# One gather in 144 moved from GpSimd to single-row copies of the sync engine, in a two-layer graph network kernel

## The chip, the cores and the metric

The kernel runs on one core of one Trainium2 chip. The metric is the device time of one execution in microseconds (us). A profiled execution also has a span, from its first to its last instruction.

## The reference

Two graph layers over 3125 nodes of 160 floats (64 scalars, 32 vectors of 3) and 103125 edges sorted by destination. Each layer does, in float32:

```
h = linear(x) * node_attr                  # 160 floats a node
w = silu(edge_features @ w1) @ w2          # 224 or 192 weights an edge
m = products of w, h[src] and edge_attr    # the gather: one row of h an edge
agg = segment_sum(m, dst)
x = layernorm(x + outputs of agg and x)
```

Layer 0 has 64 edge features and layer 1 has 10. `h[src]` is a random row for each edge, so in each layer 103125 rows of 640 B are fetched.

## The kernel before

A layer is a loop of 101 iterations (`n_iter`) of 1024 edges. An iteration i has four groups q = 0 to 3 of 256 edges, and a group has two halves h of 128 edges, one edge a partition. The engines run their own instruction streams and meet at semaphores:

- GpSimd (`edge_gathers`): for each group q it waits until the products of group q of iteration i-1 are made (`hold(pool, e.prod, i * Q + q - Q + 1)`), since they read the same `rows[:, q]`. Then it issues two indirect DMAs, 128 rows each, from `h_dram[l]` into `rows[:, q, h]`. A layer has 806 of them (the last iteration has 3 groups).
- The sync engine (SP, `edge_loads`, `body(i)`) does in this order: wait until the tensor engine has taken the features of iteration i-1 (`e.mixed`), load the features of i into the one buffer `edge_in` (one DMA of 256 KB in layer 0, two of 20 KB in layer 1), wait until all rows of iteration i-1 have landed (`e.rows`), load the row numbers of i+1. So the features of i+1 are issued only after the wait for the rows of i-1 has ended. A wait is a `hold`, which also counts a semaphore.
- The tensor engine (PE), iteration i: `radial(i,0)`, `block_placed`, `radial(i,1)`, `mix(i+1)`, `block_sums`, `radial(i,2)`, `block_placed`, `radial(i,3)`, `block_sums`. `mix(i+1)` (L670; in layer 1 L672 and L673) reads `edge_in`. `radial` (L698; in layer 1 L702) makes the edge weights of a group and waits for the products of two groups earlier. `block_sums` is L708, `block_placed` is L717.
- ScalarE makes silu of what `mix` wrote (L576) and evicts sums (L583).
- VectorE (DVE) makes the products of a group when its rows have landed and its weights are there (L1007, L1011), and between them the one-hot tables and the addition into the accumulator (L1024), whose offset it reads by a register load (L1020).

Layer 0 also carries node work for 23 of the 25 node tiles between the groups, with one store a tile by SP (`store1`). Between the layers SP stores the rows of layer 1 (L1281: 23 stores with a register in the address; L1284) after it has loaded one register (`value_load`, L1276).

Of the kernel before, what the change touches and what calls it, by code (L numbers as in the profile page):

```python
# [21 lines left out]
I32 = mybir.dt.int32  # L22
# [3 lines left out]
P = 128  # L26
TILE = 128
GROUP = 2 * TILE
Q = 4
# [7 lines left out]
D = S + 3 * V  # L37
# [62 lines left out]
    return -(-n_nodes // (NB * P)) | 1  # L100


def node_iterations(n_nodes, n_edges, n_iter, n_rows):


    at = []
    for t in range(n_rows):
        edges_before = -(-(t + 1) * P * n_edges // n_nodes) + BLOCK
        i = max(2, 1 + -(-edges_before // ITER), at[-1] + 4 if at else 2)
        if i + 3 > n_iter - 1:  # L110
            break
        at.append(i)
    return at


def gnn_kernel(nc, ins, out, n_nodes, n_edges):
# [10 lines left out]
    early = len(node_at)  # L127
    n_late = n_rows - early
    ahead_blocks = n_pairs - 3
    ahead = int(n_late > 0 and BLOCK * ahead_blocks >= -(-(early + 1) * P * n_edges // n_nodes) + BLOCK)  # L130
    n_prod = n_iter * Q - Q + last_q

    def groups(i):
        return range(last_q if isinstance(i, int) and i == n_iter - 1 else Q)
# [9 lines left out]
    with ExitStack() as ctx:  # L144
        def sb(name, shape, dt=F32):
            return ctx.enter_context(nc.sbuf_tensor(name, shape, dt))

        def sem(name):
            return ctx.enter_context(nc.semaphore(name))
# [24 lines left out]

        prod = sb("prod", [P, Q, 2, L0.pn])
        rows = sb("rows", [P, Q, 2, D])
        hot = sb("hot", [P, 2, 4, SUB])
        whot = sb("whot", [P, 2, 4, SUB, 4])
        sel = sb("sel", [P, 2, WIN, 4])
# [37 lines left out]
        def rows_of(t):  # L217
            return min(P, max(WIN, -(-(n_nodes - t * P) // WIN) * WIN))

        def own_cell(t):  # L220
            a = tile_of(t, L0)
            return Cell(a, gate_in[:, t] if t < early else a[:, 192:288],
                        a[0:96, 448:704].rearrange("p (m n) -> p m n", m=2), a[:, 0:D], rows_of(t))
# [65 lines left out]

        near_ready = sem("near_ready")  # L290
        cells_cleared = sem("cells_cleared")
        n1_tile = sem("n1_tile")
        n1_xrow = sem("n1_xrow")
        n1_scaled = sem("n1_scaled")
# [52 lines left out]
        def looped2(eng, count, body):  # L347

            body(0, 0)
            if count > 3:  # L350
                with eng.Fori(1, count - 3, 2) as i:
                    body(i, 1)
                    body(i + 1, 0)
            body(count - 2, 1)
            body(count - 1, 0)

        def nodes_at(i, offset):

            return node_at.index(i - offset) if i - offset in node_at else None
# [102 lines left out]
        def step_rows(dram):  # L462

            return dram.rearrange("(j t p) c -> j p t c", t=NB, p=P)
# [17 lines left out]
        class Edge:  # L482
            def __init__(self, n):
                self.loaded = sem(f"e{n}_loaded")
                self.mixed = sem(f"e{n}_mixed")
                self.hidden = sem(f"e{n}_hidden")
                self.weights = sem(f"e{n}_weights")
                self.index = [sem(f"e{n}_index{p}") for p in range(2)]
                self.rows = [sem(f"e{n}_rows{q}") for q in range(Q)]
                self.hot = sem(f"e{n}_hot")  # L490
                self.whot = sem(f"e{n}_whot")
                self.prod = sem(f"e{n}_prod")
                self.sel = sem(f"e{n}_sel")
                self.zsum = sem(f"e{n}_zsum")
                self.gsum = sem(f"e{n}_gsum")
                self.part = sem(f"e{n}_part")
                self.gpart = sem(f"e{n}_gpart")
                self.agg = sem(f"e{n}_agg")
                self.added = sem(f"e{n}_added")
                self.window = sem(f"e{n}_window")  # L500

        edge = [Edge(0), Edge(1)]
# [2 lines left out]
        def edge_loads(sp, l, part):  # L505
            e = edge[l]

            def nodes(i, par):

                sp.dma_start(idx[:, par], at(ins["src"], i)).then_inc(e.index[par], 16)  # L510

            def features(i):
                s = at(edge_feats[l], i)
                if l == 0:
                    sp.dma_start(edge_in[:, 0:512], s).then_inc(e.loaded, 16)
                else:
                    sp.dma_start(edge_in[0:10, 0:512], s[0]).then_inc(e.loaded, 16)
                    sp.dma_start(edge_in[32:42, 0:512], s[1]).then_inc(e.loaded, 16)

            def body(i, par):  # L520

                hold(sp, e.mixed, i)
                features(i)
                for q in range(Q):
                    hold(sp, e.rows[q], 32 * i)
                nodes(i + 1, par)

            def store1(t):
                hold(sp, n1_out, t + 1)
                sp.dma_start(h_dram[1][t * P:t * P + P], loop_cell(t).h).then_inc(n1_stored[t % 2], 16)  # L530

            if part == 0:
                nodes(0, 0)
                nodes(1, 1)
                features(0)
                return
            if l == 0:
                for i in range(1, n_iter - 1):
                    body(i, (i + 1) % 2)
                    if nodes_at(i, 6) is not None:  # L540
                        store1(nodes_at(i, 6))
            else:
                body(1, 0)
                with sp.Fori(2, n_iter - 2, 2) as i:
                    body(i, 1)
                    body(i + 1, 0)
            hold(sp, e.mixed, n_iter - 1)
            features(n_iter - 1)
            if l == 0:
                for t in range(early):  # L550
                    if node_at[t] + 6 >= n_iter - 1:
                        store1(t)

        def edge_gathers(pool, l):
            e = edge[l]

            def body(i, par):
                hold(pool, e.index[par], 8 * i + 16 - 8 * par)
                for q in groups(i):
                    hold(pool, e.prod, i * Q + q - Q + 1)  # L560
                    for h in range(2):
                        pool.indirect_dma_start(  # L562
                            out=rows[:, q, h], out_offset=None, in_=h_dram[l][0:n_nodes],
                            in_offset=bass.IndirectOffsetOnAxis(ap=idx[:, par, 2 * q + h:2 * q + h + 1], axis=0),
                        ).then_inc(e.rows[q], 16)

            looped2(pool, n_iter, body)

        def edge_silu(act, l, layer):
            e = edge[l]  # L570
# [673 lines left out]
        def _(sp):  # L1244
# [16 lines left out]
            for j in range(n_steps):  # L1261
                hold(sp, n0_out, j + 1)
                sp.dma_start(step_rows(h_dram[0])[j], h0_slots[j]).then_inc(n0_stored, 16)
            edge_loads(sp, 0, 1)

            sp.wait_ge(r1_cleared, 1)
# [15 lines left out]
            for t in range(early, n_rows):  # L1282
                hold(sp, n1_out_act, t - early + 1)
                sp.dma_start(h_dram[1][t * P:t * P + rows_of(t)], own_cell(t).h).then_inc(late_stored, 16)  # L1284
            edge_loads(sp, 1, 1)

            def store2(tiles):
# [304 lines left out]
```

## Time and profile before

| | us |
|---|---|
| median of 3 runs | 2109.53 |
| lowest, highest | 2107.34, 2118.55 |
| the profiled execution | 2115.47 |
| its span | 2113.7 |
| GpSimd, TensorE, VectorE busy in the span | 1534.3, 1889.0, 1383.4 |

A busy time is a sum of instruction durations. A TensorE busy time is modelled for pipelined matmuls, and says less of what is left than its waits do. Rows of SP show the time to issue a DMA, not its transfer.

### The profile page before, as it was taken

To read this page: it belongs to the slowest core of one execution; us is meant where nothing else is said; L and a number is where in the kernel's file an instruction comes from. 1 tells how busy PE (TensorE), PEld (TensorE's weight loads), DVE (VectorE), ACT (ScalarE), POOL (GpSimd) and SP (SyncE) were. 2 spreads that over 40 slices of the span, in tenths; PEclk is the share of its full clock that TensorE was granted. 3 is DMA by queue.
4 is the path that set the end of the run, shared out by engine and by line. 5 is a ranking of instruction groups with operands and counts; after the bars stand their busy time and mean duration, and the time that the engine had idled before them with its cause. 6 is when DMAs were issued, how large, how long until landed. Compare 5 with 4: busy or idle time off the path is not lost.

```text
span 2113.7 us, 43018 instructions
## 1 busy us (share of the span) xinstructions
PE 1889.0 (89%) x11181; PEld 1155.7 (55%) x11181; DVE 1383.4 (65%) x4732; ACT 609.6 (29%) x1405; POOL 1534.3 (73%) x1646
## 2 busy tenths in 40 slices
PE   6888899889889988998979999999999989999897
PEld 4444455555445445544545565566566656656565
DVE  6677777777777777777735555556556565556555
ACT  5133333333333333333322222222222222222222
POOL 2777777777777777777647777777777777777775
PEclk9999999999999999999978889879888898889888
DMA  6333333333333333333322222222222222222223
GB/s 183 92 92 95 98 93 94 97 96 93 95 98 93 94 95 98 91 95 93 84 78 70 72 70 70 70 66 71 72 70 70 71 71 70 71 70 68 70 71 84
DMA packets 141855, 179.46 MB, mean 85 GB/s; under 512 B 60517, under 2 KB 99941, under 8 KB 141450
## 3 DMA queue, kind: packets, MB, share of 16 engines
q0 software_dynamic: 77376, 132.16, 25.6%
q1 hardware_dynamic: 63162, 41.80, 7.1%
q10 hardware_dynamic: 1168, 3.64, 0.5%
q8 instruction: 79, 1.29, 0.3%
q14 instruction: 70, 0.57, 0.1%
HBM read 169.39 MB, written 7.95 MB: 84 GB/s over the span
## 4 chain that ended last, share of the span: by engine, by line
issue 22%; DMA 17%; POOL 17%; PE 16%; DVE 13%; SPq 1%; DVEq 1%; POOLq 1%; ACT 0%; ACTq 0%
POOL rows L562 17%; DMA rows<-h_rows,idx 16%; DVE prod L1011 7%; PE ps L702 3%; DVE prod L1007 3%; PE ps L708 3%; PE ps L717 2%; PE ps L672 1%; PE ps L698 1%; DMA edge_in<-in_edge 1%; PE ps L670 1%; PE ps L893 1%; PE ps L897 1%; DVEq L1020 1%; SPq L1281 0%
## 5 line engine op out<-in xcount | busy, mean ns | idle before, releaser
L562 POOL DMA_INDIRECT rows<-h_rows,idx x1612 | 1528.0, 948 | 564.0 <-issue 451.0
L576 ACT ACTIVATE hidden<-ps 128x128 f32<-128x128 f32 (+1 forms) x808 | 244.6, 329 | 1278.2 <-PE ps L673 507.0
L1007 DVE TENSOR_TENSOR prod<-ps,rows 128x256 f32<-128x256 f32 x806 | 339.2, 421 | 379.2 <-PE ps L702 125.5
L1011 DVE TENSOR_TENSOR prod<-ps,rows 128x288 f32<-128x288 f32 (+1 forms) x1612 | 574.3, 398 | 0.0
L717 PE MATMUL ps<-sel,part 128*128 128x96 f32 (+2 forms) x2828 | 403.8, 274 | 53.9 <-DVE acc L1024 44.9
L702 PE MATMUL ps<-weights,hidden 128*128 128x192 f32 x1612 | 426.2, 394 | 25.9 <-DVE prod L1011 22.4
L717 PEld LDWEIGHTS ps<-sel,part 128*128 128x128 f32 (+2 forms) x2828 | 354.6, 183 | 157.6 <-ACT part L583 89.9
L702 PEld LDWEIGHTS ps<-weights,hidden 128*128 128x128 f32 x1612 | 293.3, 216 | 168.9 <-ACT hidden L576 86.1
L708 PE MATMUL ps<-prod,whot 128*32 128x416 f32 (+1 forms) x3232 | 369.6, 533 | 0.3 <-issue 0.2
L1024 DVE TENSOR_TENSOR acc<-acc,ps 128x256 f32 (+1 forms) x404 | 155.7, 385 | 240.2 <-issue 212.0
L698 PE MATMUL ps<-weights,hidden 64*128 64x224 f32 x1612 | 268.9, 410 | 18.4 <-DVE prod L1011 13.0
L583 ACT ACTIVATE part<-ps 128x416 f32<-128x416 f32 (+1 forms) x404 | 192.7, 477 | 200.6 <-PE ps L708 195.0
L698 PEld LDWEIGHTS ps<-weights,hidden 64*128 64x128 f32 x1612 | 127.1, 190 | 173.9 <-ACT hidden L576 124.4
L708 PEld LDWEIGHTS ps<-prod,whot 128*32 128x32 f32 x3232 | 66.3, 112 | 227.3 <-issue 184.8
L672 PE MATMUL ps<-edge_in,weights 10*128 10x512 f32 x202 | 129.5, 725 | 41.8 <-DMA edge_in<-in_edge 37.6
L670 PE MATMUL ps<-edge_in,weights 128*128 128x512 f32 x202 | 122.8, 692 | 31.2 <-DMA edge_in<-in_edge 24.1
L994 DVE TENSOR_TENSOR whot<-hot,attr 128x128 f32<-128x128 f32 x404 | 118.8, 294 | 29.2
L673 PE MATMUL ps<-edge_in,weights 10*128 10x512 f32 x202 | 129.8, 726 | 0.0
L1000 DVE TENSOR_SCALAR sel<-weights,shift 128x128 f32<-128x128 f32 x404 | 123.0, 304 | 0.3
L990 DVE TENSOR_TENSOR hot<-iota,rel 128x32 f32<-128x32 f32 x404 | 73.9, 183 | 0.0
L672 PEld LDWEIGHTS ps<-edge_in,weights 10*128 10x128 f32 x202 | 32.1, 198 | 68.6 <-issue 62.8
L670 PEld LDWEIGHTS ps<-edge_in,weights 128*128 128x128 f32 x202 | 31.3, 195 | 62.1 <-DMA edge_in<-in_edge 40.3
(162 smaller groups left out, 1025.0 us busy)
## 6 DMA issues: line engine op xcount, KB each, us to landing
edge_in<-in_edge SPq DMA_DIRECT2D x101, 256.0 KB
rows<-h_rows,idx POOLq DMA_INDIRECT x1612
edge_in<-in_edge SPq DMA_DIRECT2D x202, 20.0 KB
h_rows<-h_out SPq DMA_DIRECT2D x46, 80.0 KB, 1.6
idx<-in_src SPq DMA_DIRECT2D x202, 4.0 KB
h_rows<-base SPq DMA_DIRECT2D x5, 400.0 KB, 5.0
attr<-in_attr ACTq DMA_DIRECT2D x1, 1616.0 KB, 15.8
out<-acc SPq DMA_DIRECT2D x4, 400.0 KB, 3.9
```

The costliest lines, as they stand in the source:

```text
L562: pool.indirect_dma_start(out=rows[:, q, h], out_offset=None, in_=h_dram[l][0:n_nodes], in_offset=bass.IndirectOffsetOnAxis(ap=idx[:, par, ...
L576: act.activation(hidden[:, q * wide:(q + 1) * wide], hid_ps[:, q * wide:(q + 1) * wide], ACT.Silu, scale=scale).then_inc(e.hidden, 1)
L583: act.activation(part[:, slot, 0:layer.pn], bank[4 + slot][:, 0:layer.pn], ACT.Copy).then_inc(e.part, 1)
L670: pe.matmul(bank[0], w1_0[:], edge_in[:, 0:512], start=True, stop=True).then_inc(e.mixed, 1)
L672: pe.matmul(bank[0], w1_1[0:10], edge_in[0:10, 0:512], start=True, stop=True)
L698: mm = pe.matmul(w[:, h, 0:layer.wn], hidden[r, q * P:(q + 1) * P], w2_0[r], start=True, stop=True)
L702: mm = pe.matmul(w[:, h, 0:layer.wn], hidden[:, c:c + P], w2_1[:], start=True, stop=True)
L708: mm = pe.matmul(bank[4 + slot][SUB * 4 * t:SUB * 4 * (t + 1), 0:layer.pn], whot[:, slot, t].rearrange("p n a -> p (n a)"), prod[:, 2 * sl ...
L717: mm = pe.matmul(agg[0:size, :, u:u + count], part[:, slot, c:c + size], sel[:, slot, :, attrs], start=(m == 0), stop=(m == len(layer.chun ...
L1007: dve.tensor_tensor(prod[:, q, :, 0:2 * S].rearrange("p h (k c) -> p h k c", k=2), w[:, :, 0:2 * S].rearrange("p h (k c) -> p h k c", k=2) ...
L1011: ins_ = dve.tensor_tensor(prod[:, q, h, 2 * S:layer.pn].rearrange("p (k i c) -> p k i c", k=layer.k, i=3), spread(w[:, h, 2 * S:layer.wn] ...
L1024: dve.tensor_tensor(a, a, bank[AGG_BANK[l]][:, 0:WIN * U], ALU.add).then_inc(e.added, 1)
```

## The change

With `FAR = 18` and 101 iterations, `n_far` is 5 in each layer. In iterations i = 18, 36, 54, 72 and 90 of each layer GpSimd leaves out the gather of the last half (q = 3, h = 1); the one gather of q = 3 that it still issues counts 32 on the semaphore, and it first waits for `far_copied`. The 128 rows of that half are fetched by SP, eight in each of the 16 iterations before the last two, into `far_rows`: per four rows one load of four registers from `far_idx`, then four DMAs of one row (640 B) with a register in the address. In the 18th iteration SP waits for all 128 and for the products of iteration i-1, and copies `far_rows` into `rows[:, 3, 1]`. The row numbers come by one DMA of 128 single elements (`far_list`). SP's loop of layer 1 is written out, GpSimd's loop has 18 iterations in its body instead of 2, and SP waits for the stores of the rows to land before each layer's fetches.

```diff
+            def far_list(k):
+                c = k % 2 * P
+                sp.dma_start(far_idx[:, c:c + P],
+                             ins["src"][FAR * (k + 1)][:, 2 * Q - 1:2 * Q].rearrange("p o -> o p"),
+                             allow_slow_non_contiguous=True).then_inc(far_listed, 16)
+
+            def far_fetch(i):
+                k, j = divmod(i - 1, FAR)
+                if k >= n_far:
+                    return
+                if j == FAR - 1:
+                    hold(sp, e.far[k], 16 * P)
+                    hold(sp, e.prod, i * Q)
+                    sp.dma_start(rows[:, Q - 1, 1], far_rows[:]).then_inc(e.far_copied, 16)
+                    return
+                if j == 0:
+                    hold(sp, far_listed, 16 * (l * n_far + k + 1))
+                    if k + 1 < n_far:
+                        far_list(k + 1)
+                for p in range(FAR_ROWS * j, min(FAR_ROWS * j + FAR_ROWS, P), 4):
+                    c = k % 2 * P + p
+                    _, nodes4 = nc.values_load_multi_w_load_instructions(
+                        far_idx[0:1, c:c + 4], engines=[mybir.EngineType.SP], min_val=0, max_val=n_nodes - 1)
+                    for m, node in enumerate(nodes4):
+                        sp.dma_start(far_rows[p + m:p + m + 1], h_dram[l][bass.ds(node, 1)]).then_inc(e.far[k], 16)
...
                 nodes(1, 1)
                 features(0)
+                if n_far:
+                    far_list(0)
                 return
             if l == 0:
                 for i in range(1, n_iter - 1):
                     body(i, (i + 1) % 2)
                     if nodes_at(i, 6) is not None:
                         store1(nodes_at(i, 6))
+                    far_fetch(i)
             else:
-                body(1, 0)
-                with sp.Fori(2, n_iter - 2, 2) as i:
-                    body(i, 1)
-                    body(i + 1, 0)
+                for i in range(1, n_iter - 1):
+                    body(i, (i + 1) % 2)
+                    far_fetch(i)
...
-            def body(i, par):
+            def body(i, par, far=None):
                 hold(pool, e.index[par], 8 * i + 16 - 8 * par)
                 for q in groups(i):
                     hold(pool, e.prod, i * Q + q - Q + 1)
-                    for h in range(2):
+                    whole = far is None or q < Q - 1
+                    if not whole:
+                        hold(pool, e.far_copied, far)
+                    for h in range(2 if whole else 1):
...
-                        ).then_inc(e.rows[q], 16)
-
-            looped2(pool, n_iter, body)
+                        ).then_inc(e.rows[q], 16 if whole else 32)
+
+            body(0, 0)
+            if n_far:
+                with pool.Fori(0, n_far) as k:
+                    for j in range(FAR):
+                        body(k * FAR + (j + 1), (j + 1) % 2, far=k * 16 + 16 if j == FAR - 1 else None)
...
+            hold(sp, n0_stored, 16 * n_steps)
             edge_loads(sp, 0, 1)
...
+            for p in range(2):
+                hold(sp, g_stored[p], 16 * ((early + 1 - p) // 2))
+            hold(sp, late_stored, 16 * n_late)
             edge_loads(sp, 1, 1)
```

## Rows read from the trace of the kernel before

**Rows 1.** Timeline, GpSimd alone: first and last gather of each layer (start, us)

```profile
36.66 1.88 POOL L562 DMA_INDIRECT rows<-h_rows,idx  x1 [34.69 <-DMA h_rows<-base]
...
1048.02 0.95 POOL L562 DMA_INDIRECT rows<-h_rows,idx  x1 [0.30 <-issue]
1080.70 0.94 POOL L562 DMA_INDIRECT rows<-h_rows,idx  x1 [31.73 <-issue]
...
2093.07 0.95 POOL L562 DMA_INDIRECT rows<-h_rows,idx  x1 [0.30 <-issue]
```

**Rows 2.** Windows: the loops; busy PE, PEld, DVE, ACT, POOL, clock, DMA share, GB/s

```profile
36.00:1050.00 1014.00, 904.68 (x5732) 504.43 (x5735) 753.79 (x2483) 335.57 (x742) 764.63 (x806) 0.96 0.37 94
1081.00:2095.00 1014.00, 934.14 (x5189) 612.19 (x5190) 590.24 (x2123) 230.90 (x604) 763.11 (x806) 0.87 0.29 70
```

**Rows 3.** Timeline, layer 1, part of two iterations

```profile
1500.51 0.69 PE L672 MATMUL ps<-edge_in,weights 10*128 10x512 f32 x1
...
1502.24 0.92 PE L702 MATMUL ps<-weights,hidden 128*128 128x192 f32 x4
...
1503.19 0.42 DVE L1007 TENSOR_TENSOR prod<-ps,rows 128x256 f32<-128x256 f32 x1 [0.98 <-PE ps L702]
1503.54 0.61 DVE L1011 TENSOR_TENSOR prod<-ps,rows 128x192 f32<-128x192 f32 x2
...
1504.16 0.95 POOL L562 DMA_INDIRECT rows<-h_rows,idx  x1 [0.30 <-issue]
...
1505.72 0.36 SPq L510 DMA_DIRECT2D idx<-in_src  x1
...
1506.33 0.29 SPq L517 DMA_DIRECT2D edge_in<-in_edge  x1
...
1506.81 0.29 SPq L518 DMA_DIRECT2D edge_in<-in_edge  x1
...
1508.61 0.69 PE L672 MATMUL ps<-edge_in,weights 10*128 10x512 f32 x1 [0.78 <-DMA edge_in<-in_edge]
...
1510.76 1.65 PE L702 MATMUL ps<-weights,hidden 128*128 128x192 f32 x4
```

**Rows 4.** Timeline, layer 0, part of an iteration

```profile
418.37 0.95 POOL L562 DMA_INDIRECT rows<-h_rows,idx  x1 [0.30 <-issue]
...
420.23 0.36 SPq L515 DMA_DIRECT2D edge_in<-in_edge  x1
...
423.50 1.13 PE L670 MATMUL ps<-edge_in,weights 128*128 128x512 f32 x2
...
425.39 0.65 PE L698 MATMUL ps<-weights,hidden 64*128 64x224 f32 x4
...
426.04 0.81 DVE L1011 TENSOR_TENSOR prod<-ps,rows 128x288 f32<-128x288 f32 x2
```

**Rows 5.** Source line L1281, SP's stores with a register address: ns min/median/max

```profile
L1281 SPq FUSED_REGOPS  x23: 46/46/51, 1060.8 to 1075.3; - x23
L1281 SPq MOVE h_rows<-h_out x23: 29/29/42, 1060.9 to 1075.4; - x23
L1281 SPq DMA_DIRECT2D h_rows<-h_out x23: 332/332/1297, 1061.0 to 1075.4; - x23
...
DMA to landing us min/median/max: 1.6/1.6/3.2
```

**Rows 6.** Source line L1276, SP's register load with its bounds check

```profile
L1276 SPq TENSOR_LOAD <-flag x1: 484/484/484, 1059.7 to 1059.7; - x1
L1276 SPq FUSED_REGOPS  x1: 197/197/197, 1060.2 to 1060.2; - x1
L1276 SPq SEQ_ASSERT  x1: 37/37/37, 1060.5 to 1060.5; - x1
```

**Rows 7.** The same, L1020 on DVE

```profile
L1020 DVEq FUSED_REGOPS  x554: 53/183/196, 53.9 to 2101.3; - x185
L1020 DVEq TENSOR_LOAD <-first x404: 298/306/326, 53.6 to 2101.0; - x135
```

More of the change, by code:

```diff
@@ L100, in node_steps @@
     return -(-n_nodes // (NB * P)) | 1
+FAR = 18
+FAR_ROWS = 8
 def node_iterations(n_nodes, n_edges, n_iter, n_rows):
@@ L131, in gnn_kernel @@
     n_prod = n_iter * Q - Q + last_q
+    n_far = max(0, n_iter - 4) // FAR
     def groups(i):
@@ L176, in gnn_kernel @@
         rows = sb("rows", [P, Q, 2, D])
+        far_rows = sb("far_rows", [P, D])
+        far_idx = sb("far_idx", [1, 2 * P], I32)
         hot = sb("hot", [P, 2, 4, SUB])
@@ L291, in gnn_kernel @@
         cells_cleared = sem("cells_cleared")
+        far_listed = sem("far_listed")
         n1_tile = sem("n1_tile")
@@ L499, in __init__ @@
                 self.added = sem(f"e{n}_added")
+                self.far_copied = sem(f"e{n}_far_copied")
+                self.far = [sem(f"e{n}_far{k}") for k in range(n_far)]
                 self.window = sem(f"e{n}_window")
@@ L564, in body @@
                             in_offset=bass.IndirectOffsetOnAxis(ap=idx[:, par, 2 * q + h:2 * q + h + 1], axis=0),
-                        ).then_inc(e.rows[q], 16)
-            looped2(pool, n_iter, body)
+                        ).then_inc(e.rows[q], 16 if whole else 32)
[4 more added lines that the diff above has]
+                        body(k * FAR + (j + 1), (j + 1) % 2, far=k * 16 + 16 if j == FAR - 1 else None)
+            if n_iter - 3 > 1 + FAR * n_far:
+                with pool.Fori(1 + FAR * n_far, n_iter - 3, 2) as i:
+                    body(i, 1)
+                    body(i + 1, 0)
+            for i in range(1 + FAR * n_far + (n_iter - 3 - FAR * n_far) // 2 * 2, n_iter):
+                body(i, i % 2)
         def edge_silu(act, l, layer):
```

## The prediction

> **What bounds the kernel now.** I read the timeline of GpSimd first. In layer 0 its first gather starts at 36.66 us and its last at 1048.02; in layer 1 the first starts at 1080.70, and the gathers go on to 2093.07 [rows 1]. Each lasts 0.95 with 0.30 before it: 1.25 us a gather, 10.0 an iteration of eight. 806 times 1.25 is 1007.5, and the two stretches are about 1012 long, so GpSimd waits for almost nothing: 5 us a layer. It sets the pace. The 0.30 is there after every gather, whatever releases it, so I count it as part of the gather.
>
> The windows say who comes next. In the two loops TensorE is busy 904.68 and 934.14 of 1014 us, VectorE 753.79 and 590.24 [rows 2]. TensorE thus needs 8.96 and 9.25 of the 10.0 us. The granted clock is 0.96 and 0.87 of full; between the levels 2.4 and 1.2 GHz that is half speed for 8% and 26% of the time.
>
> The waits at the feature load matter most here. In both layers TensorE's `mix` is released by the DMA into `edge_in` [rows 3]: it starts at 1508.61, after features issued at 1506.33 and 1506.81. So the feature load is already the latest of what `mix` needs. The change puts its fetches on SP exactly between the issue of the row numbers (1505.72) and these features.
>
> **How late the features may come.** Call P the start of the first gather of iteration i, F the time that SP spends on the fetches of an iteration. GpSimd's gather (i+1, q=2) starts at P + 15.0 and waits for the products (i, q=2).
>
> Layer 1 at full clock: P is 1504.16 (the features follow the rows of iteration i-1, whose last gather started one place before). `mix` starts at P + 4.45 [rows 3]. From `mix` (1500.51) to the radial matmuls of q=2 (1502.24, 0.92 long) and the products (1503.19, then 1503.54 plus 0.61, which is 1504.15) is 3.64 us [rows 3]. The products are there at P + 8.1 + F: in time while F is at most 6.9. At half clock the matmuls start at 1510.76 and last 1.65, that is 3.80 after `mix`; with the 0.03 and 0.96 that follow it is 4.79, and F may be 5.8.
>
> Layer 0: P is 418.37, features are issued at 420.23, `mix` starts at 423.50 = P + 5.13, radial at 425.39 with 0.65, products 0.03 + 0.34 + 0.81 later: 3.72 after `mix` [rows 3, 4]. Products at P + 8.85 + F, so F may be 6.15 (5.0 at half clock, with the 1.15 more of layer 1).
>
> Below these bounds nothing is lost: everything between is only shifted inside the 10 us that GpSimd takes anyway. Above them GpSimd waits. The delay of gather (i+1, q=2) moves iteration i+2, not i+1, so two iterations take P + 20 + (F - bound), and one loses half of F - bound.
>
> **F, term by term.** A fetch of one row is three SP instructions. In the stores with a register address they last 46, 29 and 332 ns [rows 5]. The gaps come from L517 and L518, 0.48 apart with 0.29 of issue [rows 3]: some 0.12 for three instructions, as the register work there is of the same kind, 0.04 each. One row is then 0.53 us; the low end is 0.48, the distance in [rows 3] itself (the smaller DMA).
> A load of four registers isn't in the trace. One register takes 484 ns on SP, once [rows 6], and 306 on VectorE, 404 times [rows 7]. I take 0.52 with its gap, since SP is the engine that loads here; low end 0.35.
> The bounds check is 197 and 37 ns on SP [rows 6], 183 on VectorE [rows 7], for three register operations. But three such operations in a store take 46 [rows 5]. Either comparing is slow, and each of the four values costs 0.31; or the first one waits for the loaded value, and the other three cost 0.046 + 0.037 + 0.08 = 0.16. The second is likelier, as the same number of operations is four times faster where nothing was just loaded.
> Four rows: 0.52 + 0.31 + 3 x 0.16 + 4 x 0.53 = 3.4, and F, for eight, is 6.8. Low: 0.35 + 0.29 + 3 x 0.15 + 4 x 0.48 = 3.0, F = 6.0. High: 0.52 + 4 x 0.31 + 4 x 0.53 = 3.9, F = 7.8.
>
> The Trainium skill (DMA: Bandwidth & Descriptors, section on latency and other measured facts) gives a floor of about 600 ns for a `tensor_load`. The trace disagrees downwards: 484 and 306. By the page F would be an estimated 0.2 longer and the sum some 20 us higher; the measured rows decide.
>
> **The sum**, 80 iterations with fetches in each layer, at F = 6.8:
> - Layer 0: 80 x (0.92 x 0.65 + 0.08 x 1.8) / 2 = 30 us. Layer 1: 80 x 0.26 x 1.0 / 2 = 10 us.
> - Ten gathers left out: 10 x 1.25 = 12.5 us less.
> - The copies. The last fetching iteration (the 16th) still holds `mix` back, and TensorE then needs 8.96 to the next one. The products (i-1, q=3), which the copy waits for, come 3.7 + 2.5 after that: about P + 0.4 + F of the 18th iteration, 7.2. Issue and landing (1.6 in [rows 5]) bring the copy to 9.0, and GpSimd wants its gather of q=3 at 7.5. It waits 1.5 us, ten times: 15. With F = 5 or less the copy is hidden and this is nothing.
> - The list of row numbers goes ahead of SP's stores between the layers, which run back to back (23 from 1060.8 to 1075.3 [rows 5]) and gate the first gather of layer 1: about 0.5. The new waits for the stores are waits that GpSimd makes as well, and cost nothing; if they did, it would be one feature load, under 2 us. Loops on GpSimd: its sequencer runs under the gather that is under way, so nothing, and at most the 0.3 of a gap for each of 8 turns. Traffic: 1280 rows of 640 B instead of the same bytes by gathers, nothing.
>
> 30 + 10 - 12.5 + 15 + 0.5 = +43. The profiled execution has 2115.5 (its span 2113.7 and 1.8 around it), and lies 6 above the median; the sum of differences is put on the median: 2109.5 + 43 = **2153 us**. At F = 6.0: 3 + 2 + 7 - 12.5 + 0.5 = 0, so 2110. At F = 7.8: 69 + 48 + 25 - 12.5 + 0.5 = +130, 2240.
>
> **The rivals.**
> 1. The fetches are hidden. If F is under about 5.3, by a cheap load or a row issued in 0.4, `mix` comes late but the products don't, and the copy lands in time. For it: SP sits idle most of an iteration, and all my costs have gaps that I inferred. Against: eight issues alone are 3.8 at the low end. Then the ten gathers are won: 2109.5 - 12.5 + 0.5 = 2097.5. It decides at F = 5.3, and down to 6.1 the gain shrinks to nothing.
> 2. The gain is eaten and no more, F about 6: 2105 to 2118.
> 3. A load of four costs four loads. Then 3 x 0.35 more for four rows, F = 8.9: layer 0 80 x 1.4 = 112, layer 1 80 x 1.1 = 88, copies 36, less 12: about 2334. For it: no row shows a load of several. Against: it is one instruction for a run of adjacent words.
> 4. The issue of one row itself is slow, as SP's queue takes many small DMAs close together: 23 stores with a wait in each take from 1061.0 to 1075.4 [rows 5], 0.65 apiece; then F is 7.9, the high end above, about 2245.
>
> **How the numbers follow.** Forecast (features late, F between 6.2 and 7.8) 0.60; rival 1 0.19; rival 2 0.12; rivals 3 and 4 beyond 2245 0.09. The range runs from rival 1 to the high end: 2097 to 2245; the forecast's own is 2120 to 2240. About 0.5% (10.5 us) is what a measurement can tell: faster is F below about 5.5, 0.18; same is 0.13; slower 0.69.
>
> **What would show it.** On SP, eight issues with L-numbers of `far_fetch` between idx and edge_in, 6.8 us from first to last. The wait of `mix` for the DMA of `edge_in`, now under 1 us, some 2 to 3 us in fetching iterations, and GpSimd's gathers of q=2 with 0.5 to 1.5 us before them every second iteration, mostly in layer 0; after every 18th, a wait for the copy. In the last ten iterations of each layer, without fetches, 1.25 a gather again. I am wrong if the span between features of fetching iterations stays 10.0: then F is under the bound, or the bound has slack that I didn't count. The largest risk is F: each 0.1 of it is 8 us above the bounds.

## The result: 2389 us against 2112, and where 277 us went

| | before | after |
|---|---|---|
| median of 4 runs each (us) | 2111.99 | 2389.15 |
| lowest, highest | 2107.34, 2118.55 | 2386.95, 2402.41 |
| span of the profiled execution | 2113.7 | 2385.1 |

The ratio is 1.1316, with a 95% interval of [1.129, 1.1341]. The forecast was 2153, with a range up to 2245.

**Whole span.** The page of the kernel after, its head and the row of the granted clock in 40 slices:

```profile
span 2385.1 us, 48810 instructions
PE 2020.8 (85%) x11181; PEld 1210.4 (51%) x11181; DVE 1379.7 (58%) x4732; ACT 609.5 (26%) x1405; POOL 1523.2 (64%) x1636
...
PEclk9788879889888888799967888787777788878899
```

GpSimd does 11 us less work than before (1523.2 against 1534.3) in 271 us more. TensorE is busy 132 us more with the same matmuls, and the clock row has 7s and 8s in layer 0 too, where before there were 9s.

**GpSimd again, as in [rows 1].** First and last gather of each layer (start, duration, idle before it in brackets):

```profile
35.58 1.87 POOL L603 DMA_INDIRECT rows<-h_rows,idx  x1 [33.60 <-DMA h_rows<-base]
...
1202.69 0.95 POOL L603 DMA_INDIRECT rows<-h_rows,idx  x1 [0.30 <-issue]
1236.46 0.94 POOL L603 DMA_INDIRECT rows<-h_rows,idx  x1 [32.82 <-issue]
...
2363.93 0.95 POOL L603 DMA_INDIRECT rows<-h_rows,idx  x1 [0.30 <-issue]
```

Layer 0 goes from 1011.4 to 1167.1 us (+155.7), layer 1 from 1012.4 to 1127.5 (+115.1). Between them it is 33.8 instead of 32.7. Everything is lost inside the two loops. Taking the 1.25 us of a gather as the normal distance, I listed every gather that starts over 0.15 us late: layer 0 had 5 before (3.4 us together) and has 100 after (162 us); layer 1 had 4 (4.3 us) and has 88 (122 us). Of the 100, 42 (78.9 us) are the first of q = 2 and 31 (54.2 us) the first of q = 1; in layer 1 these are 38 (83.2 us) and 15 (17.1 us).

**What GpSimd waits for, from the list of waits** (us in total, times, longest):

```profile
POOL rows L603 <- DVE prod L1062: 305.6, 241, 6.5
PE ps L721 <- DMA edge_in<-in_edge: 154.3, 60, 8.6
PE ps L723 <- DMA edge_in<-in_edge: 140.1, 52, 7.3
POOL rows L603 <- DMA rows<-far_rows: 13.2, 8, 2.9
```

The constant 0.30 of each gather is in these totals. GpSimd waits for products of VectorE, and TensorE waits for its features. Those are the two waits that the prediction named. The copy of the fetched rows (last row) is a small part. In the kernel before, the two waits for features are these:

```profile
PE ps L672 <- DMA edge_in<-in_edge: 37.6, 39, 1.8
PE ps L670 <- DMA edge_in<-in_edge: 24.1, 29, 1.7
```

So the matmuls of `mix` waited for their features in 39 of 101 iterations of layer 1 (L672) and in 29 of 101 of layer 0 (L670). In the others TensorE itself came later than the features. The prediction took the wait in [rows 3] for that of every iteration.

**SP.** One iteration, and then the source lines of a fetch (ns, minimum, median, maximum):

```profile
507.22 0.36 SPq L520 DMA_DIRECT2D idx<-in_src  x1
509.34 4.86 SPq L562 DMA_DIRECT2D far_rows<-h_rows  x8
514.32 0.36 SPq L525 DMA_DIRECT2D edge_in<-in_edge  x1
```

```profile
L559 SPq FUSED_REGOPS  x1280: 147/152/182, 49.7 to 2241.1; - x183
L559 SPq SEQ_ASSERT  x1280: 18/18/37, 49.9 to 2241.3; - x183
L559 SPq TENSOR_LOAD <-far_idx x320: 461/547/772, 48.9 to 2239.7; - x160
...
L562 SPq FUSED_REGOPS  x1280: 37/42/48, 50.8 to 2242.6; - x183
L562 SPq MOVE far_rows<-h_rows x1280: 29/29/42, 50.9 to 2242.7; - x183
L562 SPq DMA_DIRECT2D far_rows<-h_rows x1280: 224/228/325, 51.0 to 2242.7; - x183
```

From the end of the issue of the row numbers (507.58) to that of the features (514.32) are 6.74 us, of which the instructions of the fetches take 6.64: F, forecast as 6.8. So F came out nearly as forecast and cost some six and a half times what the forecast made of it (261 us against 40, by the sum further down).

**The chain of two iterations**, from the chain of work that ended last (start, duration, what):

```profile
553.52 0.36 SPq L520
...
560.64 3.37 DMA edge_in<-in_edge
564.05 2.07 PE ps L721 x2
566.12 1.55 PE ps L759 x8
567.67 1.07 PE ps L749 x4
568.87 0.42 DVE prod L1058
569.29 0.74 DVE prod L1062 x2
570.07 0.76 issue
570.83 0.95 POOL rows L603
...
574.71 2.56 DMA rows<-h_rows,idx
577.36 0.36 SPq L520
```

From one SP issue of row numbers to the one two iterations later is 23.84 us, where 16 gathers need 20. This is the loop that the prediction described, but it said 20.5 (20 and F less 6.15). Two pieces are longer. From `mix` to the end of the products is 5.98 us (564.05 to 570.03) instead of the forecast's 3.72. And between the end of the products and the gather that they release lies 0.80, which was not in the chain at all. 20.5 + 2.26 + 0.80 is 23.6.

The timeline shows one reason why `mix` is slower:

```profile
564.05 2.07 PE L721 MATMUL ps<-edge_in,weights 128*128 128x512 f32 x2 [3.11 <-DMA edge_in<-in_edge]
```

TensorE had been idle for 3.11 us. The same two matmuls take 2.07 us here and 1.13 in [rows 4]; that is the level of 1.2 GHz and that of 2.4. The lower clock comes behind the wait for the features, and so lies on the chain that has to catch up. It accounts for 0.94 us of the 2.26 in this step of the chain. The Trainium skill (TensorE: Matmul & The Clock Gate, section "Why this matters for your kernels") warns of idle gaps between bursts of matmuls because the clock falls behind them; this trace agrees at this place.

The windows of the loops, as in [rows 2] (busy PE, PEld, DVE, ACT, POOL, clock, DMA share, GB/s):

```profile
36.00:1203.00 1167.00, 989.93 (x5699) 531.76 (x5700) 749.91 (x2468) 335.05 (x741) 757.90 (x801) 0.86 0.31 83
1237.00:2364.00 1127.00, 974.78 (x5179) 635.79 (x5180) 585.90 (x2121) 231.12 (x604) 756.61 (x801) 0.82 0.24 64
```

The granted clock, 0.96 before in layer 0, is now 0.86; in layer 1 it was 0.87 and is now 0.82.

### The profile page after: what moved, and what is told of

Same layout as the page of the kernel before. It is cut to its first block, busy times and chain, and to the rows that moved or that the text cites. A ratio compares the mean times of both kernels' runs of the same rounds, so it can differ in the third digit from the quotient of the medians.

```text
span 2385.1 us, 48810 instructions
## 1 busy us (share of the span) xinstructions
PE 2020.8 (85%) x11181; PEld 1210.4 (51%) x11181; DVE 1379.7 (58%) x4732; ACT 609.5 (26%) x1405; POOL 1523.2 (64%) x1636
## 3 DMA queue, kind: packets, MB, share of 16 engines
q10 hardware_dynamic: 1168, 3.64, 0.5%
## 4 chain that ended last, share of the span: by engine, by line
PE 35%; issue 17%; SPq 16%; DMA 16%; POOL 7%; DVE 6%; ACT 1%; DVEq 1%; POOLq 0%; ACTq 0%
DMA rows<-h_rows,idx 9%; PE ps L759 7%; POOL rows L603 7%; DMA edge_in<-in_edge 7%; SPq L562 7%; SPq L559 7%; PE ps L753 7%; PE ps L768 4%; PE ps L721 4%; PE ps L723 3%; PE ps L749 3%; DVE prod L1062 3%; DVE prod L1058 1%; PE ps L944 1%; SPq L520 1%
## 5 line engine op out<-in xcount | busy, mean ns | idle before, releaser
L753 PE MATMUL ps<-weights,hidden 128*128 128x192 f32 x1612 | 443.9, 407 | 7.3 <-DVE prod L1062 6.9
L768 PEld LDWEIGHTS ps<-sel,part 128*128 128x128 f32 (+2 forms) x2828 | 374.4, 192 | 123.7 <-ACT part L634 64.3
L768 PE MATMUL ps<-sel,part 128*128 128x96 f32 (+2 forms) x2828 | 421.8, 282 | 16.7 <-DVE acc L1075 8.6
L759 PE MATMUL ps<-prod,whot 128*32 128x416 f32 (+1 forms) x3232 | 410.4, 586 | 0.2 <-issue 0.2
L753 PEld LDWEIGHTS ps<-weights,hidden 128*128 128x128 f32 x1612 | 307.0, 225 | 158.3 <-ACT hidden L627 88.7
L749 PE MATMUL ps<-weights,hidden 64*128 64x224 f32 x1612 | 287.6, 437 | 3.1 <-DVE prod L1062 2.4
L721 PE MATMUL ps<-edge_in,weights 128*128 128x512 f32 x202 | 153.3, 850 | 161.0 <-DMA edge_in<-in_edge 154.3
L723 PE MATMUL ps<-edge_in,weights 10*128 10x512 f32 x202 | 147.0, 815 | 144.6 <-DMA edge_in<-in_edge 140.1
L724 PE MATMUL ps<-edge_in,weights 10*128 10x512 f32 x202 | 147.3, 817 | 0.0
L1051 DVE TENSOR_SCALAR sel<-weights,shift 128x128 f32<-128x128 f32 x404 | 133.2, 330 | 0.3
```

Of the source, the lines that this page charges most:

```text
L721: pe.matmul(bank[0], w1_0[:], edge_in[:, 0:512], start=True, stop=True).then_inc(e.mixed, 1)
L723: pe.matmul(bank[0], w1_1[0:10], edge_in[0:10, 0:512], start=True, stop=True)
L749: mm = pe.matmul(w[:, h, 0:layer.wn], hidden[r, q * P:(q + 1) * P], w2_0[r], start=True, stop=True)
L753: mm = pe.matmul(w[:, h, 0:layer.wn], hidden[:, c:c + P], w2_1[:], start=True, stop=True)
L759: mm = pe.matmul(bank[4 + slot][SUB * 4 * t:SUB * 4 * (t + 1), 0:layer.pn], whot[:, slot, t].rearrange("p n a -> p (n a)"), prod[:, 2 * sl ...
L768: mm = pe.matmul(agg[0:size, :, u:u + count], part[:, slot, c:c + size], sel[:, slot, :, attrs], start=(m == 0), stop=(m == len(layer.chun ...
```

## Experiments

Each was timed or looked at beside the kernel before on the same chip (medians 2112.68 to 2118.4). "Stretch" is from the start of the first to the start of the last gather of a layer.

**e1: the fetches alone.** GpSimd gathers all rows as before, SP fetches as after, and there is no copy; the fetched rows are read by nobody.

```diff
-                    hold(sp, e.prod, i * Q)
-                    sp.dma_start(rows[:, Q - 1, 1], far_rows[:]).then_inc(e.far_copied, 16)
...
-                    whole = far is None or q < Q - 1
+                    whole = True
```

> SP fetches the rows as in the changed kernel, but GpSimd gathers all 1612 blocks itself and nothing reads the fetched rows; the result stays the reference's. Theory A, the loss lies in SP's time ahead of the feature loads (6.64 us for the fetches of an iteration): the loss stays, 270 to 290 us above before, about 2390. Theory B, the waits for the copy and the longer GpSimd loop cost the time: at most 10 us above before, 2120.

One run: 2392.71 us. The stretches are 1170.3 and 1130.3, against 1167.1 and 1127.5 after. The whole loss is there without any gather left out and without any copy. The rest of the change, five gathers less and five copies more a layer, makes a difference of about 3 us a layer; each stretch here is read from one profiled execution, and e9 below shows that 3 us is less than two such executions of the same code differ by.

**e2: everything but the fetches.** No single rows and no list of row numbers; in the first iteration of each 18 one DMA brings rows 0 to 127 of h into `far_rows`. The output thus has wrong rows for ten blocks of 128 edges.

```diff
+                if j == 0:
+                    sp.dma_start(far_rows[:], h_dram[l][0:P]).then_inc(e.far[k], 16)
...
-                for p in range(FAR_ROWS * j, min(FAR_ROWS * j + FAR_ROWS, P), 4):
-                    ...
```

> GpSimd leaves out the ten gathers and waits for the copy, as in the changed kernel, but SP fills the buffer with one DMA of the first 128 rows in place of 128 single ones, so those ten blocks of edges use wrong rows. Theory A: nothing holds the features back, the copy lands in time, and ten gathers of 1.25 us are won: 2097 to 2101. Theory B: slower than before by most of 280 us.

2120.83 us (2117.64 to 2122.22), 1.0037 with [1.0024, 1.0049]; stretches 1015.4 and 1010.8. Without fetches all but 8 us of the loss of 277 is gone, but the ten gathers left out have won nothing either: 2097 to 2101 was expected. The late gathers cost 13.4 us in layer 0 and 9.9 in layer 1. More than half of the first and a third of the second are turns of GpSimd's loop, whose body now has 18 iterations: the gather after a turn starts 0.3 to 2.5 us late, 7.0 us in layer 0 for four turns and 3.0 in layer 1. The prediction had put at most 0.3 us on a turn. The first turn on GpSimd's timeline:

```profile
226.61 0.94 POOL L593 DMA_INDIRECT rows<-h_rows,idx  x1 [0.30 <-issue]
229.11 0.94 POOL L593 DMA_INDIRECT rows<-h_rows,idx  x1 [1.55 <-issue]
```

**e3: no bounds check.** The four checks after a load are gone, so that F is 4.56 us.

```diff
-                        far_idx[0:1, c:c + 4], engines=[mybir.EngineType.SP], min_val=0, max_val=n_nodes - 1)
+                        far_idx[0:1, c:c + 4], engines=[mybir.EngineType.SP], min_val=0, max_val=n_nodes - 1,
+                        skip_runtime_bounds_check_because="row numbers of the graph, below n_nodes by construction")
```

> The changed kernel with its register loads unchecked. By its trace a check of four values takes 1.04 us, so the fetches of an iteration fall from 6.64 to 4.56 us. Theory A: that is below the 6.15 and 6.9 us that I worked out as bounds of the two layers, so all or nearly all of the loss goes: 2098 to 2125. If TensorE's lower clock after its waits at the features matters by itself, a part stays, as mix still comes 4.5 us late: up to 2180. Theory C, the 1280 small DMAs slow the gathers or the features by contention: the loss stays above 200 us.

2252.41 us (2240.45 to 2255.21), 1.0643 with [1.0609, 1.0676]; stretches 1103.1 and 1057.6. F is 2.08 shorter and the time falls by 137 us, 64 in layer 0 and 70 in layer 1. But by the bounds of the prediction (5.0 at the lowest) F = 4.56 should cost nothing, and it still costs 6%. TensorE's part of the timeline shows the same picture as after:

```profile
317.88 0.65 PE L750 MATMUL ps<-weights,hidden 64*128 64x224 f32 x4
322.40 1.68 PE L722 MATMUL ps<-edge_in,weights 128*128 128x512 f32 x2 [3.87 <-DMA edge_in<-in_edge]
324.00 1.62 PE L760 MATMUL ps<-prod,whot 128*32 128x416 f32 x8
```

**e4: the same fetches in another place.** SP does them after the features and ahead of its wait for the rows, where it sits idle; only the copy stays behind.

```diff
                 features(i)
+                far_fetch(i, False)
                 for q in range(Q):
                     hold(sp, e.rows[q], 32 * i)
...
-                    far_fetch(i)
+                    far_fetch(i, True)
```

> The changed kernel with the fetches moved between the feature load and SP's wait for the rows, where SP stands idle; same number of instructions and DMAs. Theory A: nothing is held back any more and the ten gathers are won: 2097 to 2103. Theory C, contention of the 1280 small DMAs: still slower than before, by what the contention costs, up to 280 us.

In the first of each 18 iterations SP now also waits for the copy before, as the fetches start earlier. 2120.01 us (2116.72 to 2129.99), 1.004 with [1.002, 1.006]; stretches 1019.6 and 1006.1. Expected was 2097 to 2103. All 1280 small transfers, loads and checks are still made, and all but 7 of the 277 us are gone. So the cause is neither the traffic of the small DMAs nor SP's work as such, but that they stand between the row numbers and the features. On SP's timeline the features follow the row numbers again at once:

```profile
307.59 0.36 SPq L520 DMA_DIRECT2D idx<-in_src  x1
308.06 0.37 SPq L525 DMA_DIRECT2D edge_in<-in_edge  x1
310.19 4.87 SPq L564 DMA_DIRECT2D far_rows<-h_rows  x8
317.51 0.36 SPq L520 DMA_DIRECT2D idx<-in_src  x1
```

**e5: e4 with a short loop on GpSimd.** The 18 iterations become a nested loop with two in its body and two written out.

```diff
-                    for j in range(FAR):
-                        body(k * FAR + (j + 1), (j + 1) % 2, far=k * 16 + 16 if j == FAR - 1 else None)
+                    with pool.Fori(0, FAR // 2 - 1) as m:
+                        body(k * FAR + m * 2 + 1, 1)
+                        body(k * FAR + m * 2 + 2, 0)
+                    body(k * FAR + FAR - 1, 1)
+                    body(k * FAR + FAR, 0, far=k * 16 + 16)
```

> The kernel with the fetches ahead of the wait for the rows, and GpSimd's body of 18 iterations written as a loop of two iterations inside the loop of 18. Its predecessor lost 6.9 and 4.9 us at the first gather after the eight turns of the long loop. Theory: GpSimd's sequencer has to fetch the instructions of a long body anew at each turn (2.6 us between the branch and the next instruction); with the short body these waits go and 10 to 12 us are won against the 2120 of the predecessor: 2106 to 2111, which is before or just under it. Rival: the waits at the turns come from the first use of new semaphore values or from the copy of the iteration before; then it stays at 2120.

2117.63 us (2105.88 to 2127.79), 1.0016 with [0.9994, 1.0038]; stretches 1014.9 and 1000.7. GpSimd's timeline around the first turn, e4 and then e5:

```profile
223.63 0.95 POOL L605 DMA_INDIRECT rows<-h_rows,idx  x1 [0.30 <-issue]
226.00 0.94 POOL L605 DMA_INDIRECT rows<-h_rows,idx  x1 [1.42 <-issue]
```

```profile
223.83 0.95 POOL L605 DMA_INDIRECT rows<-h_rows,idx  x1 [0.30 <-issue]
225.08 0.95 POOL L605 DMA_INDIRECT rows<-h_rows,idx  x1 [0.30 <-issue]
```

The wait at the turn is gone. The time can be told neither from that of e4 nor from before; 2106 to 2111 was expected. The profiled execution is the fastest of the ten (2105.88 us). In it layer 1 takes 1000.7 us for 801 gathers, 1.25 each. In layer 0 late gathers come to 13.4 us, mostly waits for products, where they were 3.4 before; e9 shows how much of such differences lies in the execution.

**e7: half the fetches.** e1 without the check and with four rows an iteration instead of eight: F is about 2.3. The rows are read by nobody.

> GpSimd gathers everything itself, SP fetches only four rows an iteration, unchecked, and nobody reads them: 2.3 us ahead of the features in place of 4.56 and 6.64. If there were a slack of 6 us as I had predicted, nothing is lost but the turns of the long GpSimd loop: 2112 plus 12, 2124. If the loss grows from the start, by the line through 6.64 us (280 lost) and 4.56 us (140 lost, or 150 without the gathers left out), it crosses zero near 2.5 us: 2124 to 2160. The traces of before show a slack at the products of 3.3 us in the middle and near zero in the worst iterations, so I expect 2135 to 2155.

2143.12 us (2135.54 to 2148.85), 1.0122 with [1.0081, 1.0163]; stretches 1028.3 and 1019.0 with all 806 gathers. The turns of the loop take only 1.2 us of this in layer 0 and nothing in layer 1, so nearly all of the 28 us above before is the price of the fetches. A delay of 2.3 us, about a third of the bound of the prediction, isn't free: in 21% of the iterations of layer 0 a gather of q = 1 has nothing left to spare, in the kernel before in 2%. All 20 late gathers of q = 1 in layer 0 (17.2 us) and all 8 in layer 1 (7.2 us) wait for products of an iteration in which TensorE also sums a node tile.

**e6 and e11: TensorE kept busy in layer 0.** e6 puts two idle 512-column matmuls ahead of TensorE's wait for the features, right behind its last work. In e11 they are paced: SP counts a semaphore after four and after eight rows, and TensorE makes one at each count. The wait for what ScalarE makes (`e.hidden`) moves ahead of them. Everything else is as after; the code is that of e11.

```diff
+                wait(pe, e.hidden, Q * i)
...
+                    for n in (1, 2):
+                        pe.wait_ge(paced, 2 * ((FAR - 2) * k + j) + n)
+                        pe.matmul(bank[0], ident[:], r0[:, 0:512], start=True, stop=True)
                 pe.wait_ge(e.loaded, loads * i + loads)
-                wait(pe, e.hidden, Q * i)
```

> The changed kernel, and in layer 0's fetching iterations TensorE does two idle matmuls of 512 columns (some 0.6 us each, overwritten by the mix) before it waits for the features. Theory, the fall of the granted clock after waits of 3 us and more is part of the loss: the clock of layer 0's loop rises from 0.86 to 0.93 or more, and its gathers take 1167 less some 50 to 80 us although TensorE has 100 us more to do. Rival, the clock falls but the path through the late features doesn't feel it, and the loss is all of uneven iterations and late products: 1167 or up to 60 us more. Layer 1 is not touched and stays at 1127.

> The changed kernel; in layer 0 SP signals after four and after eight fetched rows, and TensorE does one idle matmul of 512 columns (overwritten by the mix) at each signal, so within its wait for the features and before these can land. If the fall of the clock after that wait is part of the loss, the clock of layer 0's loop rises from 0.86 to above 0.93 and its gathers take 20 to 80 us less than 1167; the two idle matmuls, which two such in the kept-busy kernel put ahead of everything, now delay only iterations in which TensorE is late anyway. If the clock only follows the loss, 1167 or some 20 us more. Layer 1 is not touched: 1127.

One run each: 2407.11 and 2401.05 us. The windows of layer 0, e6 and then e11:

```profile
36.00:1206.00 1170.00, 1055.71 (x6031) 566.11 (x6035) 747.00 (x2468) 335.02 (x741) 756.19 (x800) 0.96 0.33 82
```

```profile
36.00:1209.00 1173.00, 1059.88 (x6025) 559.71 (x6025) 747.82 (x2472) 335.14 (x741) 758.77 (x800) 0.96 0.33 82
```

The clock is back at 0.96 and the stretch isn't a microsecond shorter (1171.8 and 1173.6, after 1167.1). Keeping the clock in this way, with the work that it adds to TensorE, wins nothing.

**e8: even iterations.** The node work is left out of the loop of both layers but for one tile; the other 24 tiles follow after the loop, which is why the total grows. Only the stretches count here.

```diff
-    return at
+    return at[:1]
```

> The changed kernel with one node tile in each layer's loop in place of 23; the other 24 are done after the loop, where they cost extra time, so only the stretches of gathers are to be compared (1167.1 and 1127.5 us in the changed kernel, 1011 and 1012 before). Theory, uneven TensorE iterations (7.6 to 13.2 us from mix to mix, the long ones with a node tile) had used the slack that I gave to the features: without them the stretches of gathers shrink to 1060 to 1110 us in both layers, as the features still come 6.6 us late and two iterations then take 21.3 us by their chain. Rival, the late features cost the same in every iteration, node work or not: the stretches stay within 15 us of 1167 and 1127.

One run, 2730.59 us; the stretch of layer 0 is 1165.9, the clock in it 0.80. TensorE is busy 105 us less and the loss stays the same. But it moves: the late gathers of q = 1 fall from 31 (54.2 us) to 5 (8.5 us), and those of q = 2 rise from 42 (78.9 us) to 50 (127.2 us). Layer 1 is the same picture: its stretch is 1133.2 against 1127.5 and the clock in it 0.78. Taken alone, the node work isn't the cause either.

**e12 and e13: both at once.** e12 is e8 with the paced matmuls of e11; e13 is e12 without the bounds check (F 4.56).

> One node tile in the loop and the two paced idle matmuls together, so layer 0 has even iterations and, if these hold it, full clock. Theory, the clock fall and the uneven iterations stand in for each other: what is left is the chain through the late features, 6.64 + 13.85 as predicted + 0.8 us from the products to the gather that they release, 21.3 us for two iterations. 80 x 0.65 = 52 us above 1011, with 7 for the turns of the long loop and up to 10 for the copies less 6 for five gathers: the gathers of layer 0 take 1065 to 1085. Rival, a third cause: they stay above 1140.

> The same with unchecked register loads, 4.56 us of fetches. Theory: the chain of two iterations is 19.2 us, under the 20 of GpSimd, so the late features cost nothing in even iterations at full clock, and the gathers of layer 0 take 1011 + 7 for the turns + 5 for copies - 6 = 1010 to 1025. Rival: 1070 or more, as in the unchecked kernel with uneven iterations and falling clock (1103).

One run each, 2685.72 and 2512.57 us with the node work behind the loop. The stretches of layer 0 are 1105.6 and 1031.0, each between what the theory (1065 to 1085, 1010 to 1025) and what the rival (1140, 1070) expected. The windows from 36 to 1050, e12 and then e13:

```profile
36.00:1050.00 1014.00, 855.95 (x4884) 394.09 (x4884) 585.93 (x1850) 191.08 (x555) 688.24 (x728) 0.96 0.34 85
```

```profile
36.00:1050.00 1014.00, 895.15 (x5260) 420.55 (x5261) 636.86 (x2003) 206.44 (x601) 744.65 (x787) 0.97 0.37 92
```

In the same 1014 us GpSimd issues 806 gathers before, 728 in e12 and 787 in e13. Layer 0 side by side ("node work in the loop" makes iterations of TensorE uneven; the signals of e11 to e13 add about 0.1 us to F):

| kernel | F (us) | node work in the loop | clock | stretch (us) |
|---|---|---|---|---|
| before | 0 | yes | 0.96 | 1011.4 |
| e7 | 2.3 | yes | 0.95 | 1028.3 |
| e3 | 4.56 | yes | 0.91 | 1103.1 |
| e13 | 4.56 | no | 0.97 | 1031.0 |
| after | 6.64 | yes | 0.86 | 1167.1 |
| e11 | 6.64 | yes | 0.96 | 1173.6 |
| e8 | 6.64 | no | 0.80 | 1165.9 |
| e12 | 6.64 | no | 0.96 | 1105.6 |

At F = 6.64, low clock and uneven iterations stand in for each other: to remove one changes nothing, to remove both takes away 62 us. At F = 4.56 they are worth 72 together. e12 and e13 differ in F alone, by 2.08 us, and in time by 75.

**e9 and e10: versions in layer 1 alone.** Since the profiled execution of e5 wins in layer 1 only, e9 is e5 with the whole change left out of layer 0. e10 fetches 12 rows an iteration, unchecked, and so leaves out a gather every 12 iterations.

```diff
+    fars = (0, n_far)
...
-            e = edge[l]
+            e, n_far = edge[l], fars[l]
```

> Fetches ahead of the wait for the rows and the short GpSimd loop as before, but in layer 1 alone; layer 0 is that of the kernel before. In the kernel with both layers the gathers of layer 1 took 1000.7 us (12 less than before) and those of layer 0 1014.9 (4 more). Expected: 8 to 12 us under before, 2101 to 2105, if that holds. Rival, the gain of layer 1 was the better clock of one execution: within 4 us of before.

> The same with 12 rows an iteration, unchecked, so every 12th iteration and eight gathers left out in layer 1. SP needs 12 x 0.41 + 3 x 0.58 = 6.7 us in a stretch where it stood idle for about 8. Expected: three gathers more are won than with every 18th, 12 to 15 us under before, 2098 to 2101. Rival, TensorE (9.0 of 10.0 us busy in layer 1) becomes the bound: no better than the kernel with every 18th.

e9: 2114.72 us against 2117.96, 0.9984 with [0.9966, 1.0001]. e10: 2116.81, 0.9995 with [0.9979, 1.0011]. Neither can be told from no change; 2101 to 2105 and 2098 to 2101 were expected. Their traces also show how far one execution is from another. Layer 0 has no fetches here and its gathers are those of the kernel before, yet its stretch is 1018.3 in e9 and 1018.9 in e10 against 1011.4. Layer 1 of e9 has the instructions of e5, and takes 1007.4 against 1000.7. So a difference of up to about 7 us between two stretches, each of one execution, can't be put down to the code.

## Why the prediction was wrong

- **Where the loss would come from: right for q = 2.** Features late behind the fetches, products late behind them, GpSimd waiting at q = 2: trace, e1 and e4 show these steps. The waits at q = 1 (54.2 and 17.1 us), q = 3 and q = 0 were not in the forecast.
- **F: right in sum, by errors that cancel.** A check costs 0.26 us (152 + 18 ns and gaps) for each of the four values, 1.04 for four instead of 0.79: the second of the two readings of [rows 6] and [rows 5], that only the first check waits, was the wrong one. A row costs 0.41 instead of 0.53, as its issue takes 228 ns and not the 332 of [rows 5]. A load of four registers is 547 ns without its gaps, against 0.52 with them. The rivals 3 (four loads) and 4 (slow issue) are excluded by these rows, rival 1 by e7 and e3: F under 5.3 did cost.
- **The bound on F, "below these bounds nothing is lost": the step that failed.** It gave F = 6.15 as free in layer 0 and 6.9 in layer 1 at full clock. F = 4.56 costs 6% (e3) and F = 2.3 costs 1.2% (e7). The bound was put together from pieces of single iterations, and took `mix` to products as 3.72 and 3.64 us. Over 97 iterations of a layer after, this distance is 3.84, 4.90 and 5.97 (10%, median, 90%) in layer 0 and 3.64, 4.45 and 5.87 in layer 1: 3.64 is the shortest there is, and 3.72 is under the shortest of layer 0. Before, it was 3.84, 5.03 and 5.64, and 3.64, 4.95 and 5.80, so in layer 0 it was no shorter at a clock of 0.96. In e11, where the clock is kept, the median is 3.84. In the iteration of [rows 4] itself the products that gather (i+1, q=2) needs ended 5.00 us after `mix`, as VectorE had node work to do first, and 4.88 before the gather:

```profile
427.69 0.81 DVE L1011 TENSOR_TENSOR prod<-ps,rows 128x288 f32<-128x288 f32 x2
433.38 0.95 POOL L562 DMA_INDIRECT rows<-h_rows,idx  x1 [0.30 <-issue]
```

- **The 0.80 us from products to gather.** No gather in any of these traces starts less than 0.79 us after the end of the products that it needs, and the bound left this out. The distance at q = 2 in layer 0 of the kernel before has a median of 4.12 us, 2.9 at 10%, 0.79 at least and 5.0 at most. With 0.80 taken off, the bound is 5.35 in layer 0 at full clock and 4.2 at half. F = 4.56 costs 64 us less than 6.64 in layer 0 but still 92 more than before, at a clock of 0.91, so this term alone doesn't explain the miss.
- **Even iterations: failed.** "Everything between is only shifted inside the 10 us" leaves out that a late `mix` holds back all the work of TensorE behind it, which needs some 9 of the 10 us. `mix` comes 5.01, 5.73 and 8.50 us after the iteration's first gather before (5%, median, 95%), not 5.13 always. From one `mix` to the next it is 12.6 us in the middle of the 23 iterations with a node tile, and 7.6 in the ones behind them. An estimate from these numbers: after a `mix` at P + 5.13 + F, with 12.6 to the next one, 3.84 to the products and 0.80 to a gather due at P + 25, F may be 2.6, and not 6.15 (and less where the distance is longer; it goes up to 14.3). The late gathers fit this. Those of q = 1 behind an iteration with a node tile are all of them in e7, 18 of 23 in e3 and 19 of 31 after (42.5 of 54.2 us). e13 against e3 (1031.0 and 1103.1) fits it too, though the clock differs there as well. And GpSimd can't make up what it waited, as it needs 10.0 of the 10.0.
- **The clock: failed.** The share of half speed was taken from before and held fixed. It went from 0.96 to 0.86 in layer 0 with the waits that the change makes; where the waits are filled with matmuls (e6, e11) it stays at 0.96.
- **The sum.** Late features were put at 30 and 10 us. What the stretches leave for them is 155.7 + 6.3 (five gathers) - 5.4 (copies) - 6.9 (turns, from e4) = 150 in layer 0, and 115.1 + 6.3 - 5.4 - 4.9 = 111 in layer 1. That is 221 us more than forecast, most of the miss of 236 (2389 less 2153). The copies, forecast 15, are 13.2 in the list of waits, 10.8 without the constant 0.30. The stretch between the layers is 1.1 longer, forecast 0.5. The turns of the loop, "at most the 0.3 of a gap" each, are 0.2 to 2.5, together 10.0 us in e2 and 11.8 in e4, but 1.2 in e7, where no gather is left out.

**How far the cause is shown.** That the place of the fetches makes the loss is shown (e1, e4), and that it shrinks with F (e3, e7). That with the clock kept and even iterations together the loss in layer 0 is 62 us smaller, and with either alone no smaller, is shown by single runs; how the two work together is argued. By the chain alone, F + 13.85 + 0.80 = 21.3 us for two iterations, 80 iterations would lose 52 us at F = 6.64; e12 has 1105.6 less 1000.7 (801 gathers without a wait, e5), less 10.0 for the turns in its own trace, in which no copy is late: 95. At F = 4.56 it would lose nothing, and e13 has, by the same sum with 7.8 for its turns, 22. What the rest is stays open: the paced matmuls are work of TensorE as well (by 1059.88 - 989.93 at least 70 us in the layer), and no run has the high clock at F = 6.64 without them. How the 150 us split between clock and spread can't be said, as the two don't add up. In layer 1 the clock was never kept. Its node work was out of its loop in e8, e12 and e13: the stretches are 1133.2 and 1143.9 at F = 6.64, against 1127.5 after, and 1050.5 at F = 4.56, against 1057.6 in e3, so that alone wins little or nothing there as well.

## What to carry to other kernels

A slack put together from pieces of single iterations is the best case and not the bound: read each piece as a distribution over all iterations (its median, its worst tenth and its extreme), and follow a delay also into the work that waits behind it in the same queue. Here the bound looked at the products right behind `mix` alone; an iteration with extra work for TensorE had by estimate some 2.6 us to spare, and F = 2.3 was already not free. A delay in front of TensorE can also lower the clock of just those matmuls that have to catch up, so a chain that is to absorb it should be priced at the lower level too. And when an in-order queue gets new work, look first for the place where it waits anyway: ahead of SP's wait for the rows the same fetches leave a time that can't be told from the time before (e5).

## What the runs showed of the hardware

- After a turn of GpSimd's loop with 18 iterations in the body the next gather starts 0.2 to 2.5 us late in e2 and e4, and within 0.2 us of its time with the short nested body (e5). With the same long body and no gather left out ahead of the turn it is 0.04 to 1.1 us late in e1 and at most 0.6 in e7, so the long body isn't the whole reason. The queue that brings instructions moved more packets in the kernel after:

```profile
q14 instruction: 174, 1.43, 0.2%
```

(Packets, MB, share, of the kernel after.) Before there are 70 packets, in e4 174 and in e5, which differs from e4 in GpSimd's loop alone, 131. But e1 has 174 as well, and its turns are cheaper. That the turn waits for instructions to be brought in is one reading of this, and not shown.
- A bounds check of one loaded register on SP is 0.26 us with its gaps, so 4 checks cost about twice what the load of the four registers costs (0.55).
- SP issues a single row with a register in the address in 0.41 us, and 1280 of them in a run left the gathers undisturbed where SP had time for them (e5, layer 1: 801 gathers in 1000.7 us in the profiled execution).
- From the end of VectorE's products to the start of an indirect gather on GpSimd that waited for them it is never under 0.79 us, and 0.81 in most of those that waited.
